# A cross-attention and ternary feed-forward layer on eight cores: the score maxima taken from masked first parts, three banks for the exponentials' scores and two shared ones

**Profiler page.** The page is one execution under the profiler, slowest core; times in us unless marked ns, Lnnn a source line. Parts: engine busy times, 40 slices in busy tenths (PEclk is TensorE's granted clock), DMA queues, the critical chain, the costliest instruction groups (busy, mean ns, idle before and its releaser), DMA issues.

```text
span 269.4 us, 5523 instructions; the slowest of 8 cores (263.9 to 269.4 us)
## 1 busy us (share of the span) xinstructions
PE 225.6 (84%) x1432; PEld 103.6 (38%) x1432; DVE 186.3 (69%) x346; ACT 178.0 (66%) x287; POOL 83.0 (31%) x69
## 2 busy tenths in 40 slices
PE   0835666977997875969999999999999999999975
PEld 0420101411131111114544334544445679867731
DVE  0388879577678772786888888879743686774631
ACT  0253206796779999797757867777888367675860
POOL 8302006962479611962031020003131330520000
PEclk9985555555589799795999999999999999999988
DMA  5998998999917044620000023000201103233111
GB/s 133 259 349 155 256 252 253 158 247 272 324 40 234 3 123 114 176 61 0 1 2 4 11 69 80 0 3 21 56 9 39 41 2 100 59 82 117 41 39 39
DMA packets 22636, 28.43 MB, mean 106 GB/s; under 512 B 2032, under 2 KB 16528, under 8 KB 22608
## 3 DMA queue, kind: packets, MB, share of 16 engines
q1 hardware_dynamic: 22608, 28.09, 39.1%
HBM read 15.73 MB, written 1.05 MB: 62 GB/s over the span
## 4 chain that ended last, share of the span: by engine, by line
PE 59%; DVE 10%; DMA 9%; issue 8%; SPq 7%; ACT 3%; POOL 2%; DVEq 0%; ACTq 0%; POOLq 0%
PE pv L544 10%; PE s L530 10%; PE ring L580 8%; PE s L506 7%; DMA rope_c<-rope_b 6%; SPq L334 5%; PE ring L589 4%; PE s L580 3%; PE s L598 3%; DMA table_const<-in_table_t 2%; PE ring L620 2%; DVE maxima L1481 2%; PE ring L483 2%; PE s L589 2%; PE s L620 2%
## 5 line engine op out<-in xcount | busy, mean ns | idle before, releaser
L1481 DVE TENSOR_REDUCE maxima<-s 128x1 bf16<-128x512 f32 x128 | 84.8, 684 | 23.3 <-PE s L506 22.7
L1060 ACT ACTIVATE probs<-s 128x512 f32<-128x512 f32 x128 | 74.0, 594 | 24.2 <-PE s L530 23.4
L506 PE MATMUL s<-stacks 96*128 96x512 bf16 (+1 forms) x96 | 44.6, 475 | 12.8 <-DVE maxima L1481 12.5
L530 PE MATMUL s<-stacks 97*128 97x512 bf16 x96 | 40.4, 425 | 3.1 <-ACT probs L1060 2.8
L544 PE MATMUL pv<-probs,v_ext 128*17 128x512 f32 x256 | 36.8, 649 | 0.3 <-ACT probs L1060 0.3
L506 PEld LDWEIGHTS s<-stacks 96*128 96x128 bf16 (+1 forms) x96 | 9.3, 100 | 47.4 <-issue 45.9
L1873 POOL TENSOR_TENSOR stacks<-stacks,stage_a 128x512 f32<-128x512 f32 x8 | 10.1, 1273 | 41.9 <-DVE stage_a L1578 41.9
L1873 POOL TENSOR_TENSOR stage_a<-stage_a 128x512 f32<-128x512 f32 x8 | 10.4, 1299 | 35.7 <-DVE stage_a L1578 35.7
L530 PEld LDWEIGHTS s<-stacks 97*128 97x128 bf16 x96 | 9.6, 100 | 24.7 <-issue 22.9
L1867 POOL TENSOR_SCALAR stage_a<-stage_a,w_inv 128x1024 f32<-128x1024 f32 x16 | 18.0, 1146 | 0.0
L1046 ACT ACTIVATE wg<-stage_a 128x1024 bf16<-128x1024 f32 x6 | 6.3, 1054 | 17.0 <-DMA stage_a<-in_wg_t 17.0
(11 more groups left out here) (160 smaller groups left out, 393.0 us busy)
## 6 DMA issues: line engine op xcount, KB each, us to landing
stacks<-parts SPq DMA_DIRECT2D x36, 128.0 KB, 3.2
stage_a<-in_wg_t SPq DMA_DIRECT2D x8, 512.0 KB, 8.1
stage_b<-in_wu_t SPq DMA_DIRECT2D x8, 512.0 KB, 9.1
stage_a<-in_wd_t SPq DMA_DIRECT2D x8, 512.0 KB, 11.0
stage_a<-stage_a SPq DMA_DIRECT2D x32, 64.0 KB
stacks<-stacks SPq DMA_DIRECT2D x32, 64.0 KB
stage_b<-parts SPq DMA_DIRECT2D x12, 128.0 KB, 2.4
c_in<-in_ctx SPq DMA_DIRECT2D x4, 256.0 KB, 5.1
```

The lines of the kernel that those rows point to most:

```text
L506: pe.matmul(s1[p][:, :], q_stack[b][0:rows, h, 128 * c:128 * (c + 1)], k_stack[b][0:rows, h, :], start=True, stop=True).then_inc(s1_full[p ...
L530: pe.matmul(s2[(32 * b + n) % S2][:, :], k_stack[b][0:STACK + 1, h, 128 * c:128 * (c + 1)], q_stack[b][0:STACK + 1, h, :], start=True, sto ...
L1060: act.activation(probs[:, n % 8, :], s2[(32 * b + n) % S2][:, :], ACT.Exp, scale=SCALE).then_inc(exp_done, 1)
L1481: dve.reduce_max(maxima[:, c, h:h + 1], s1[p][:, :], AXX).then_inc(s1_max[p], 1)
```

**Starting point.**

- time, median of 3 runs (lowest to highest): 272.3 us (272.25 to 272.45)
- profiled execution: 271.24 us, span of its slowest core 269.4 us
- spans of the 8 cores: 263.9 to 269.4 us
- busy: PE (matmul), DVE (VectorE), ACT (ScalarE), POOL (GpSimd): 225.6, 186.3, 178.0, 83.0 us
- maxima on VectorE (line 1481): 128 x 684 ns = 84.8 us by the page, 23.3 us idle before
- exponentials on ScalarE (line 1060): 128 x 594 ns = 74.0 us by the page, 24.2 us idle before
- shares of the chain of waits: PE 59%, DVE 10%, DMA 9%, issue 8%, the DMA queue's own instructions 7%
- granted TensorE clock: 0.50 from 20 to 60 us, 0.83 from 120 to 140 us, 1.00 from 140 to 250 us

**Computes.**

```python
def layer(x, c):                       # x, c: (32, 128, 512) float32
    x = x + attention(layernorm(x), c)
    return x + ffn(layernorm(x))

def attention(x, c):                   # 8 heads of 16 channels, 512 positions each side
    q, k, v = Wq @ x + bq, Wk @ c + bk, Wv @ c + bv
    q, k = rope(q), rope(k)            # turns channels 0..7 of each head: r*cos + neg_half(r)*sin
    p = softmax(q.T @ k / sqrt(16))    # for each head, 512 x 512
    return Wo @ (p @ v) + bo

def ffn(x):                            # 512 -> 2048 -> 512, ternary weights, 8-bit activations
    gate, up = bitlinear(x, w_gate), bitlinear(x, w_up)
    return bitlinear(hadamard(silu(gate) * up), w_down)

def bitlinear(x, w):
    return act_quant(x) @ weight_quant(w).T   # absmax of each token; -1, 0, 1 times mean |w|
```

**Patch.**

- A zeroed tile `masked` holds, for each head, q's first part in that head's 16 rows and zeros elsewhere. Eight DMAs of 16 rows an entry (`mask`) write it. `score_max` of every entry multiplies it with k's first part on all 128 rows, and waits for its head's copy, not for the stacks.
- Twelve stack DMAs an entry remain for `scores`.
- The half-turned rows of q and k come from extra projections (`project_turned`, fp32, 64 output rows) with permuted weights, for all entries; `shift` goes.
- `scores` has 3 PSUM banks, the shared ring 2.
- `y_out` goes: VectorE takes y's maximum from PSUM, and ScalarE rounds straight from PSUM, 512 columns at a time.
- `centred` and `yqT` lie in memory that other tiles have left.
- `RING` and the order of the work on every engine are written anew. All 16 halves of entry 2's gate and up products now stand behind `scores(3, 31)` in TensorE's order; in the kernel before, 9 of them stood ahead of it.

```diff
-S2 = 2
+S2 = 3
 SHARED = 7 - S1 - S2
 
-def term_rows(b, r):
-
-    if b == 0 and r == 0:
-        return slice(0, DH)
-    lo, step = (DH + r - 1, len(Q_TERMS) - 1) if b == 0 else (r, len(Q_TERMS))
-    return slice(lo, lo + step * (DH - 1) + 1, step)
+def term_rows(r):
+
+    return slice(r, r + len(Q_TERMS) * (DH - 1) + 1, len(Q_TERMS))
...
-        rope_a, rope_b, rope_c = (sb(f"rope_{i}", [128, 2, T], F32) for i in "abc")
-        parts = sb("parts", [128, 3, 2, T], BF16)
...
+        leads = sb("leads", [128, 3, T], BF16)
+        rests = sb("rests", [128, 2, 2, T], BF16)
+        masked = sb("masked", [128, NH, T], BF16)
+        proj_const = sb("proj_const", [128, 2 * 194], F32)
...
+        turn_w = {n: proj_const[:, 258 + 64 * i:258 + 64 * (i + 1)] for i, n in enumerate(("q", "k"))}
+        turn_b = {n: proj_const[0:64, 386 + i:387 + i] for i, n in enumerate(("q", "k"))}
...
                 engine.nop(nofuse=True)
 
+        def lead(b, w):
+
+            return leads[:, w * (1 + b % 2), :]
+
+        def both_leads(b):
+            return leads[:, 0:2 + b % 2:1 + b % 2, :]
+
         def turn(engine, b):
 
-            moved(engine, "q", b)
-            moved(engine, "k", b)
-            engine.wait_ge(shifted, 16 * SHIFTS * b)
+            for name in ("turned_q", "turned_k", "q", "k"):
+                moved(engine, name, b)
...
-            def shift(b):
-
-                hold(sp, sin_done, 2 * b)
-                hold(sp, part3, b - 1)
-                if b == 1:
-                    hold(sp, first_parts[0], 3)
-                    hold(sp, first_parts[1], 3)
-                for i in range(SHIFTS):
-                    src = i ^ 1
-                    sp.dma_start(rope_c[32 * i:32 * (i + 1), :, :], rope_b[32 * src:32 * (src + 1), :, :]) \
-                      .then_inc(shifted, 16)
-
...
+            def mask(b, h):
+
+                if b == 0:
+                    hold(sp, zeros_set, 1)
+                    hold(sp, first_parts[0], 1)
+                else:
+                    n = 32 * (b - 1) + KC * h + KC - 1
+                    hold(sp, part1, b)
+                    hold(sp, s1_full[n % S1], n // S1 + 1)
+                sp.dma_start(masked[h:h + NH * (DH - 1) + 1:NH, h, :], leads[h:h + NH * (DH - 1) + 1:NH, 0, :]) \
+                  .then_inc(masked_in[h], 16)
...
+            def stack_of(b, w, part):
+                if b == 0:
+                    hold(sp, first_parts[w], part + 1)
+                else:
+                    hold(sp, (part1, part2, part3)[part], b)
+                slot_free(b)
...
+                src = lead(b, w) if part == 0 else rests[:, part - 1, w, :]
+                for r, term in enumerate(terms):
+                    if term == part:
+                        sp.dma_start(dst[term_rows(r), :, :], src).then_inc(stacked, 16)
...
+            load_x(1)
+            load_x(0)
+            load_consts(1)
+            load_consts(0)
+            load_weight(0, 0)
+            load_c(0)
+            load_weight(0, 1)
             load_c(1)
-            load_consts(1)
-            load_x(0)
-            load_consts(0)
-            load_c(0)
             load_consts(2)
-            load_weight(0, 0)
-            load_x(3)
-            load_weight(0, 1)
...
+            def project_turned(b, name):
+
+                begin("turned_" + name, b)
+                pe.wait_ge(proj_in, 16)
+                if name == "q":
+                    pe.wait_ge(xn_done, b + 1)
+                    src = xn[:, :]
+                else:
+                    pe.wait_ge(c_loaded[b], 16)
+                    src = c_in[:, b % 2, :]
+                end("turned_" + name, b, pe.matmul(bank("turned_" + name, b)[0:64, :], turn_w[name], src, start=True, stop=True))
...
-                rows = DH if b == 0 else STACK
                 if n == 0:
-                    pe.wait_ge(led, 32 * (b + 1))
-                if n == 0 and b > 0:
-                    pe.wait_ge(stacked, 16 * STACK_DMAS * (b + 1))
+                    pe.wait_ge(first_parts[1] if b == 0 else part1, max(b, 1))
+                if c == 0:
+                    pe.wait_ge(masked_in[h], 16 * (b + 1))
                 wait(pe, s1_max[p], i)
-                pe.matmul(s1[p][:, :], q_stack[b][0:rows, h, 128 * c:128 * (c + 1)],
-                          k_stack[b][0:rows, h, :], start=True, stop=True).then_inc(s1_full[p], 1)
+                pe.matmul(s1[p][:, :], masked[:, h, 128 * c:128 * (c + 1)], lead(b, 1),
+                          start=True, stop=True).then_inc(s1_full[p], 1)
 
             def max_transpose(b, g):
...
-            scores(0, 26)
+            score_max(2, 0)
+            scores(0, 28)
+            for n in range(1, 3):
+                score_max(2, n)
...
+            scores(3, 31)
+            for n in range(0, 2):
+                hadamard_rows(n, 1)
+            weigh(3, 7)
+            hadamard_rows(0, 2)
+            gate_up(2, 'gate', 2, 0)
+            gate_rows(2)
+            gate_up(2, 'up', 1, 0)
+            hadamard_rows(1, 2)
+            attn_out(3)
+            gate_up(2, 'up', 0, 0)
+            gate_up(2, 'gate', 1, 0)
+            gate_up(2, 'gate', 0, 0)
...
-            def y_out(b, j):
+            def round_y(b, j):
 
                 wait(act, yq_done, 2 * (b - 1) + j // 2 + 1)
-                full(act, f"y{j}", b)
-                free(f"y{j}", b, act.activation(ys[:, 512 * j:512 * (j + 1)], bank(f"y{j}", b)[:, :], ACT.Copy))
-
-            def round_y(b, half):
-
                 act.wait_ge(y_factor_done, 2 * (b + 1))
-                part = ys[:, 1024 * half:1024 * (half + 1)]
-                act.activation(part, part, ACT.Copy, bias=ROUND, scale=sc3[:, b, 3:4]).then_inc(y_rounded, 1)
+                free(f"y{j}", b, act.activation(ys[:, 512 * j:512 * (j + 1)], bank(f"y{j}", b)[:, :], ACT.Copy,
+                                                bias=ROUND, scale=sc3[:, b, 3:4]))
...
-            def sin_direct(b, w):
+            def rope_sin(b, w):
+
+                name = "turned_" + ("q", "k")[w]
+                if b == 0:
+                    dve.wait_ge(table_in, 16)
+                if b == 1:
+                    dve.wait_ge(first_parts[w], 3)
+                wait(dve, part3, b - 1)
+                full(dve, name, b)
+                free(name, b, dve.scalar_tensor_tensor(rope_c[0:64, w, :], bank(name, b)[0:64, :], turn_b[("q", "k")[w]],
+                                                       sin_s[0:64, :], ALU.add, ALU.mult))
...
 
             def absmax_y(b, j):
-                moved(dve, f"y{j}", b)
-                dve.tensor_reduce(ymax[:, b, j:j + 1], ys[:, 512 * j:512 * (j + 1)], AXX, ALU.max,
+                full(dve, f"y{j}", b)
+                dve.tensor_reduce(ymax[:, b, j:j + 1], bank(f"y{j}", b)[:, :], AXX, ALU.max,
                                   apply_absolute_value=True).then_inc(ymax_done, 1)
...
 
                 full(dve, f"yT{half}", b - 1)
-                dve.wait_ge(y_rounded, 2 * b + half + 1)
+                for j in (2 * half, 2 * half + 1):
+                    moved(dve, f"y{j}", b)
                 dve.tensor_scalar(yq[:, 1024 * half:1024 * (half + 1)], ys[:, 1024 * half:1024 * (half + 1)],
```

More of the change, by code:

```diff
@@ L282, in load_c @@
                 if b >= 2:
-                    for name in ("k", "v"):
+                    for name in ("k", "turned_k", "v"):
                         full(sp, name, b - 2)
@@ L402, in _ @@
[L402 to L407, removed]
+            mask(0, 2)
+            mask(0, 0)
+            mask(0, 3)
+            stack_of(0, 0, 1)
+            stack_of(0, 0, 0)
+            load_weight(0, 4)
+            mask(0, 4)
+            mask(0, 1)
+            load_weight(0, 5)
+            stack_of(0, 1, 0)
+            stack_of(0, 0, 2)
+            stack_of(0, 1, 1)
@@ new lines, in _ @@
+            mask(0, 7)
+            mask(0, 6)
+            stack_of(0, 1, 2)
+            load_weight(0, 6)
+            mask(0, 5)
+            load_weight(0, 7)
+            load_c(3)
+            load_c(2)
+            load_weight(1, 0)
+            mask(1, 2)
+            mask(1, 1)
+            load_weight(1, 1)
+            mask(1, 0)
+            stack_of(1, 1, 0)
+            mask(1, 3)
+            load_weight(1, 2)
+            stack_of(1, 0, 1)
+            stack_of(1, 1, 2)
+            stack_max(0, 0)
@@ L408, in _ @@
             load_weight(1, 3)
-            stack_lead(1)
-            for n in range(1, 3):
-                stack_part(1, n)
+            stack_of(1, 0, 2)
+            mask(1, 4)
+            stack_of(1, 0, 0)
             load_weight(1, 4)
-            stack_max(0, 0)
+            stack_of(1, 1, 1)
+            for n in range(5, 7):
+                mask(1, n)
             load_weight(1, 5)
-            shift(2)
+            mask(1, 7)
             for n in range(6, 8):
                 load_weight(1, n)
-            for n in range(0, 5):
+            load_weight(2, 0)
@@ L419, in _ @@
+            mask(2, 1)
```

(334 more changed lines are left out.)

1026 lines of the change are left out of this document (391 added, 635 removed), and 32 rows, old and new, of the table RING.

**Forecast.** TensorE was taken to bound the kernel from 120 us, so only the part before could shrink. The terms 272.3 - 8 + 2 + 1 - 1.5 gave 265.8 us; the forecast was 265.5 us, between 258 and 272 us.

**After the run.** Faster: a run takes 3.5% less time than it did.

The changed kernel took 262.4 us (median of 4 runs, 262.1 to 264.3) against 272.3 us beside it (272.2 to 272.5): a ratio of 0.965, with a 95% interval of 0.961 to 0.970. It is 9.8 us faster. A few executions of any of these kernels take several per cent longer, with the cores of one die at a lower granted clock; ratios and comparisons here leave them aside. The profiled execution of the changed kernel was the slowest of its four.

The account below looks back on a forecast made before the run.

Parts of the forecast that it names:

- its largest term: Before 120 us: half of the 16.1 us of shift transfers in the chain of waits comes back, 8 us.
- two costs that it charged: Eight more fp32 projections, counted as 2 us, and zeroing masked columns with later table loading, about 1 us at the start.
- TensorE bounds the kernel from 120 us on: From 160 to 180 us TensorE is busy for all 20 us at full clock; only the part before 120 us can shrink.
- The maxima no longer wait for shift and stack transfers: Early chain: maxima start after first parts and one head's copy; half of 16.1 us of shift transfers returns, 8 us.
- The exponentials' third bank: Attention: with maxima of batches 1 to 3 ahead and a third bank, exponentials are short of work less often; no own term.
- The bank that the shared ring gives up: Shared ring of matmul banks: one fewer costs TensorE nothing where it is saturated already.
- The clock: Early stage: from 40 to 60 us TensorE is busy 15.3 us at half clock; taken as given, without a term.
- Eight projections at 2.05 us each: Half-clock stage: added fp32 projections cost 16.4 us of TensorE at most, mostly in its idle time; counted as 2 us.
- About 1 us lost at the start: Start: zeroing the masked columns and loading the table later cost about 1 us.
- The tail, 1.5 us: End: no y copy before its maximum, rounding in halves from PSUM; 9 to 10 us off ScalarE, 1.5 off the chain.
- The rival: Half-clock stage: added projections and small copies fall there, FFN work piles up after last exponentials; about 276 us, slower 0.13.
- The small copies of its condition: Half-clock stage: the rival's condition that single-file small copies, with the added projections, fall where TensorE is three quarters busy.

**Why the prediction was right, and which of its steps were not.**

**The main cause.** The changed kernel is faster because TensorE gets more of its work done before it becomes the full engine at 140 us: 117.4 us are left for it there instead of 123.6 us. At the end of the early stage TensorE has been busy as long as before, at a granted clock of 0.88 instead of 0.74. That takes several parts at once. TensorE hardly pauses after 140 us, so what is left there nearly sets the span; the table says where the time is decided, and the single experiments say what decides it:

| kernel | PE busy after 140 us | time of that execution | median |
|---|---|---|---|
| changed | 117.4 us | 264.3 us | 262.4 us |
| changed, entry 0's maxima's products on 16 rows | 120.9 us | 267.7 us | 267.4 us |
| before, with free maxima | 122.6 us | 271.3 us | scattered |
| before, with free maxima and 128 rows everywhere | 123.2 us | 270.8 us | 270.9 us |
| before | 123.6 us | 271.2 us | 272.3 us |
| before, entry 0's maxima's products on 128 rows | 123.9 us | 271.6 us | 271.6 us |
| changed, two score banks used | 125.8 us | 274.6 us | 274.2 us |
| changed, maxima waiting for the stacks | 131.3 us | 280.2 us | 281.1 us |

Taken out of the changed kernel one at a time, the freedom of the maxima from the stacks is worth 18.7 us, the third score bank 11.8 us, and entry 0's products on all 128 rows 5.0 us. These sum to 35.5 us, over three times the gain of 9.8 us, so they are no shares of it. The new order of work is written for all of them: it puts maxima early and FFN work late, and stalls where one part is missing. Put into the kernel before, free maxima and 128 rows together changed nothing (ratio 0.998, 0.994 to 1.002), and entry 0's 128 rows alone changed nothing either (0.999, 0.995 to 1.003). The gain therefore needs, beside the free maxima, something of what that kernel still lacked: the new order, its third bank, the turned projections in place of the shift transfers, or several of them.

**What stays open.** How much of the gain is the third bank's, how much the order's and how much that of the turned projections, which no run took out or put in alone. The old order projects k of entries 1 and 3 before q of entry 1, and both keep their shared bank until VectorE has turned q of entry 1. With two shared banks q would wait for a bank that never comes free, so the third score bank cannot be had in the old order, and that was not tried on the chip.

Point by point:

- *Forecast 265.5 us, range 258 to 272, faster.* Measured 262.4 us. Direction and range held; the gain was 9.8 us against the 6.8 us forecast. The terms of the sum give 265.8 us, 0.3 us more than the forecast. That it came so near is in part luck: its largest term stands on a wrong step, and two costs that it charged, 3 us together, do not show.
- *TensorE bounds the kernel from 120 us on, and only what lies before can shrink.* Right: before the change it was busy for 19.2 us of 20 from 120 to 140 us and for all of the time from there to 250 us. In the changed kernel it is full only from 140 us (15.5 us of 20 from 120 to 140 us).
- *The maxima no longer wait for shift and stack transfers; half of the 16.1 us that the chain spent on the shifts comes back, 8 us.* That the maxima must be free of the stacks holds in the new order: with the stack wait put back the changed kernel took 281.1 us, with a single wait of 15.0 us at entry 2. With the wait taken out of the kernel before, where it was 1.8 us, nothing was gained. The shifts are the step that no run bears out. The copies that write the first parts of q and k started at 42.7, 69.8 and 105.7 us for entries 1, 2 and 3 before the change, and at 41.4, 68.0 and 111.3 us after it, so the maxima's operands stood at most 1.8 us sooner, and entry 3's 5.6 us later. For entry 1 GpSimd began to add the turned rows at 32.7 us instead of 40.2 us, but ScalarE could not overwrite the first parts until entry 0's had been copied out. ScalarE's row in the changed kernel (start, length, engine, line, what, idle before) puts the wait down to a mask copy:

```profile
41.36 1.06 ACT L1173 ACTIVATE leads<-rope_a 128x1024 bf16<-128x1024 f32 x1 [7.45 <-DMA masked<-leads]
```

  By these rows the shifts' time did not come back at the place that the prediction named. No run separates this from the new order, and nothing shows the 8 us as a gain of the shifts.
- *The exponentials' third bank, named beside the free maxima without a term of its own.* This was the under-priced step. Without it the changed kernel took 274.2 us, and TensorE waited 8.8 us for ScalarE's banks from 20 to 200 us instead of 0.8 us.
- *The bank that the shared ring gives up costs TensorE nothing where it is full.* This holds: after 140 us TensorE was idle for 5.8 us before the change and for 5.4 us after it.
- *The clock.* The prediction took the half clock of the early stage as given, and its sum has no term for it. It had lasted from about 19 to 77 us in the kernel before; in the changed kernel it lasted from about 27 to 54 us and from about 74 to 78 us. With entry 0's products on 16 rows in place of 128 it lasted until 70 us and the time was 267.4 us, 5.0 us more. The same 128 rows in the kernel before brought nothing, 271.6 us: there the clock rose early too, but fell back at 60 us. The page "TensorE: Matmul & The Clock Gate" of the Trainium skill says in its Part 1 that "the default state is throttled, and activity releases the throttle"; in the early stage of both kernels the traces agree that it rose behind a stretch of unbroken work. They differ from the page in where it starts: the granted clock was 1.00 from the beginning of both, 8 and 10 us ahead of TensorE's first product. And 15 us without a pause, with products on 16 rows among the others, did not release it (0.50 from 50 to 65 us).
- *Eight projections at 2.05 us each, 16.4 us at most, counted as 2 us.* One took 1.94 us at half clock and 1.04 us at full. Up to 140 us TensorE was busy only 0.7 us longer than before, as the higher clock shortened the rest of its work. Nothing shows the 2 us as lost, though no run took these projections out.
- *About 1 us lost at the start.* Wrong in sign. The first product for the maxima started at 21.9 us instead of 26.5, though the zeroing of the masked columns took 3.5 us; x was loaded first, and the zeroing ran beside the loads. The first maximum started at 25.5 instead of 27.9 us.
- *The tail, 1.5 us, from y's maximum and rounding straight out of PSUM.* The stretch from the last y product's end to the span's end went from 15.4 to 13.5 us, 1.9 us. ScalarE's busy time fell by 9.1 us, where 9 to 10 had been said. No run changed this part alone, so its mechanism is read from the traces only.
- *The rival, FFN work piling up behind the last exponentials, about 276 us.* It did pile up: the last exponential starts 12.8 us earlier, while the span ends only 6.6 us earlier. But the exponentials' earlier end more than paid for it. The small copies of its condition did hold up the first parts of entry 1, by 7.4 us. The 274.2 us without the third bank are near the rival's time, but there TensorE waits for score banks, which is not what the rival named.

**What to carry to other kernels.**

Where one engine is full in the late stage, ask of each change how much of that engine's work it moves ahead of the point where it fills; here a table of its busy time after that point put variants in the order of their times wherever they were more than 1 us apart. Parts of a change that was ordered as a whole have no separate prices: take them out of the new kernel and put them into the old one before giving any of them the credit. A wait in an in-order engine costs what stands behind it (the wait for one stack was 1.8 us in the old order and 15.0 us in the new), a transfer that leaves the chain may gain little where another takes its place, and a third buffer between two engines that both do other long work can be worth more than the wait rows on its tile let one expect.

**What the runs showed of the hardware that was not expected.**

- In two runs of the same instructions TensorE's granted clock depended on how many rows the maxima's products read. With 16-row products in the mix it was busy from 50 to 65 us without a pause at 0.50; with 128 rows in the same instructions the clock went from 0.50 to full at about 54 us, after the engine had been busy since 49.2 us. Seven eighths of the 128 rows were zeros in the stationary operand, and it rose all the same. Rows are not the whole of it: in the kernel before, TensorE was busy without a pause from 68.0 to 76.7 us, on products of 96, 97 and 128 rows, and was granted 0.50 until then. What decides between these cases stays open.
- The clock did not hold where the faster engine ran out of work: in the old order with 128-row products it went up to 1.00 from 55 to 60 us at 2.5 us busy of 5, and was at 0.50 again from 60 to 70 us.
- At half clock a product of 512 columns took the same time on 16 rows as on 128, about 0.6 us.
